# Experts of a routed feed-forward: 128-row products plus pairs of 64-row tiles in place of two 96-row products

### Which function is being tuned?

```python
xf = x.reshape(-1, D)                              # 592 x 192
scores, idx = jax.lax.top_k(xf @ Wg, 2)
weights = softmax(scores)
out = zeros((N, D))
for k in range(2):
    # buf[e, c]: the token in place c of expert e, N where the place is empty
    xg = xpad[buf]                                 # 8 x 88 x 192
    h = einsum('ecd,edh->ech', xg, W1)             # W1: 8 x 192 x 1024
    act = h[..., :512] * silu(h[..., 512:])
    ye = einsum('ech,ehd->ecd', act, W2)           # W2: 8 x 512 x 192
    out = out.at[buf.reshape(-1)].add((w_buf[..., None] * ye).reshape(E * capacity, D), mode='drop')
```

### What does the change do?

The channels are cut into 128 and 64 in place of 96 and 96.

- Gather: one set of 128-row outputs for each of four quarters of the places (q0, q1: first choices, q2, q3: second choices), 40 matmuls; then the remaining 64 channels, with the first choices in partitions 0 to 63 and the second choices in 64 to 127 of one PSUM bank, 40 matmuls. The three extra rows are gathered by 40 more, after the first expert's up, at partitions 0, 32, 64 and 96 of one bank.
- The remaining channels are copied to both halves of a 128-partition tile, so that each half holds them all: VectorE copies the first choices, ScalarE the second.
- W1 is packed on the host as 128 rows of 1,536 numbers: the first 1,024 for channels 0 to 127, the other 512 with two 64-row blocks above each other. Each expert's up is 8 matmuls of 128 rows and then 8 of 64 rows, which alternate between the two halves.
- The loads are written as one unrolled loop over the experts, W1[e] and then W2[e]; before it was W1[e+1] and then W2[e].
- The scatters of an expert wait for one scatter of the expert before each, that of the other choice; odd experts begin with the second choice. Empty places have separate dump rows for even and odd experts.
- The loops of the expert stage are unrolled on all engines.

```diff
@@ -94,7 +96,7 @@
         tri = sb("tri", [P, P], BF16)
         ones = sb("ones", [P, P], BF16)
         iota = sb("iota", [P, KSLOTS], F16)
-        w1s = [sb(f"w1_{i}", [DK, 2, 2 * H]) for i in range(2)]
+        w1s = [sb(f"w1_{i}", [P, W1C]) for i in range(2)]
         w2s = [sb(f"w2_{i}", [P, HC, D]) for i in range(2)]
 
...
         flat = mix[:].rearrange("p a c n -> p (a c n)")
-        xgT = flat[0:DK + EXT, 0:2 * SLOTS].rearrange("p (k s) -> p k s", k=2)
+        xgM, xgR = (flat[:, i * SLOTS:(i + 1) * SLOTS] for i in range(2))
+        extT = flat[0:EXT, 2 * SLOTS:3 * SLOTS]
         thg = [dA[i][:, 0:4 * CAP].rearrange("p (q s) -> p q s", q=2) for i in range(2)]
         gt = [Cs[i][:, 0:4 * CAP].rearrange("p (q s) -> p q s", q=2) for i in range(2)]
         act_t = [sb(f"act{i}", [P, HC, 2 * CAP]) for i in range(2)]
...
+        def choices(e):
+
+            return (0, 1) if e % 2 == 0 else (1, 0)
...
-            def load_up(e, slot, done):
-
-                sp.wait_ge(s_hp[1], done)
-                sp.dma_start(w1s[slot][:], a["W1"][bass.ds(e, 1)].rearrange("o p k h -> (o p) k h")).then_inc(s_w1[slot], 16)
-
-            def load_down(e, slot, uses):
-
-                sp.wait_ge(s_yec[slot], (uses + 1) * TOP)
-                sp.dma_start(w2s[slot][:], a["W2"][bass.ds(e, 1)].rearrange("o p k h -> (o p) k h")).then_inc(s_w2[slot], 16)
-
-            load_up(2, 0, 1)
-            with sp.Fori(0, E // 2 - 2) as j:
-                for i in range(2):
-                    load_up(j * 2 + (i + 3), 1 - i, j * 2 + (i + 2))
-                    load_down(j * 2 + (i + 2), i, j + 1)
-            load_up(E - 1, 1, E - 2)
-            for i in range(2):
-                load_down(E - 2 + i, i, E // 2 - 1)
+            for e in range(2, E):
+                sp.wait_ge(s_hp[1], e - 1)
+                sp.dma_start(w1s[e % 2][:], a["W1"][e]).then_inc(s_w1[e % 2], 16)
+                sp.wait_ge(s_yec[e % 2], TOP * (e // 2))
+                sp.dma_start(w2s[e % 2][:], a["W2"][e]).then_inc(s_w2[e % 2], 16)
 
         @block.gpsimd
         def _(pool):
...
@@ -453,18 +448,19 @@
             pool.wait_ge(s_dest, 5)
 
 
-            pool.wait_ge(s_fill, 16 * (TILES + 1))
+            pool.wait_ge(s_fill, 16 * (TILES + 2))
             for e in range(E):
-                if e > 0:
-                    pool.wait_ge(s_yst[(e - 1) % 2], 16 * TOP * ((e - 1) // 2 + 1))
-                    pool.sem_inc(s_yfree[(e - 1) % 2], 1)
-                for k in range(TOP):
-                    pool.wait_ge(s_yec[e % 2], TOP * (e // 2 + 1) + k + 1)
+                for n, k in enumerate(choices(e)):
+                    if e > 0:
+                        pool.wait_ge(s_yst[(e - 1) % 2][1 - k], 16 * ((e - 1) // 2 + 1))
+                    pool.wait_ge(s_yec[e % 2], TOP * (e // 2) + n + 1)
                     pool.indirect_dma_start(
                         out=a["out"], out_offset=bass.IndirectOffsetOnAxis(ap=destu[:, k * E + e:k * E + e + 1], axis=0),
                         in_=ye[e % 2][:, k, :], in_offset=None, compute_op=ALU.add
-                    ).then_inc(s_yst[e % 2], 16)
-            pool.wait_ge(s_yst[(E - 1) % 2], 16 * TOP * (E // 2))
+                    ).then_inc(s_yst[e % 2][k], 16)
+            for i in range(2):
+                for k in range(TOP):
+                    pool.wait_ge(s_yst[i][k], 16 * (E // 2))
 
         @block.scalar
         def _(act):
...
@@ -604,37 +600,46 @@
             for q in range(4):
                 act.wait_ge(s_g[0], q + 1)
                 cols = slice(q * SLOTS // 4, (q + 1) * SLOTS // 4)
-                nc.scalar.activation(xgT[0:DK, 0, cols], ps[0:DK, 4 + 2 * (q % 2), 0:SLOTS // 4], ACT.Copy,
+                nc.scalar.activation(xgM[:, cols], ps[:, 4 + q, 0:SLOTS // 4], ACT.Copy,
                                      scale=1.0 / SPLIT).then_inc(s_gc[0], 1)
 
-            for i in range(2):
...
+            def copy_out(e):
+                i = e % 2
+                for n, k in enumerate(choices(e)):
+                    if e > 1:
+                        act.wait_ge(s_yst[i][k], 16 * (e // 2))
+                    act.wait_ge(s_ye[i], TOP * (e // 2) + n + 1)
+                    w = (k * E + e) * EXT + 1 + k
                     nc.scalar.activation(ye[i][:, k, :], ps[0:CAP, 4 + 2 * k + i, 0:D], ACT.Copy,
-                                         scale=info[:, bass.ds(j * (2 * EXT) + ((k * E + i) * EXT + 1 + k), 1)]).then_inc(s_yec[i], 1)
-
-            gate_tanh(0, 0)
-            act.wait_ge(s_info, 1)
-            nc.scalar.activation(info[:], ps[0:CAP, 6, 0:TOP * E * EXT], ACT.Copy).then_inc(s_ic, 1)
-            act.wait_ge(s_ic, 1)
-            with act.Fori(0, E // 2 - 1) as j:
-                gate_tanh(j, 1)
-                copy_out(j, 0)
-                gate_tanh(j + 1, 0)
-                copy_out(j, 1)
-            gate_tanh(E // 2 - 1, 1)
-            copy_out(E // 2 - 1, 0)
-            copy_out(E // 2 - 1, 1)
+                                         scale=info[:, w:w + 1]).then_inc(s_yec[i], 1)
+
+            for pair in range(2):
+                act.wait_ge(s_g[1], pair + 1)
+                cols = slice((2 + pair) * SLOTS // 4, (3 + pair) * SLOTS // 4)
+                for half in range(2):
+                    nc.scalar.activation(xgR[half * REST:(half + 1) * REST, cols], ps[REST:P, 2 + pair, 0:SLOTS // 4], ACT.Copy,
+                                         scale=1.0 / SPLIT).then_inc(s_gc[2], 1)
+            gate_tanh(0)
+            act.wait_ge(s_ep, 1)
+            for q in range(4):
+                nc.scalar.activation(extT[:, q * SLOTS // 4:(q + 1) * SLOTS // 4], ps[32 * q:32 * q + EXT, 5, 0:SLOTS // 4],
+                                     ACT.Copy, scale=1.0 / SPLIT).then_inc(s_ec, 1)
+            for e in range(1, E):
+                gate_tanh(e)
+                if e == 1:
+                    act.wait_ge(s_info, 1)
+                    nc.scalar.activation(info[:], ps[0:CAP, 7, 0:TOP * E * EXT], ACT.Copy).then_inc(s_ic, 1)
+                    act.wait_ge(s_ic, 1)
+                copy_out(e - 1)
+            copy_out(E - 1)
 
         @block.vector
...
-            for q in range(4):
-                dve.wait_ge(s_g[1], q + 1)
-                cols = slice(q * SLOTS // 4, (q + 1) * SLOTS // 4)
-                V.tensor_scalar(xgT[:, 1, cols], ps[0:DK + EXT, 5 + 2 * (q % 2), 0:SLOTS // 4], 1.0 / SPLIT, None,
-                                ALU.mult).then_inc(s_gc[1], 1)
+            for pair in range(2):
+                dve.wait_ge(s_g[1], pair + 1)
+                cols = slice(pair * SLOTS // 4, (pair + 1) * SLOTS // 4)
+                for half in range(2):
+                    V.tensor_scalar(xgR[half * REST:(half + 1) * REST, cols], ps[0:REST, 2 + pair, 0:SLOTS // 4],
+                                    1.0 / SPLIT, None, ALU.mult).then_inc(s_gc[1], 1)
...
@@ -1122,70 +1127,83 @@
             keep_warm(8, 3)
             pe.wait_ge(s_xl, 1)
 
-            for q, k in ((0, 0), (1, 0), (0, 1), (1, 1), (2, 0), (2, 1), (3, 0), (3, 1)):
-                if q == 0 and k == 1:
-                    pe.wait_ge(s_ext, 4)
-                if q >= 2:
-                    pe.wait_ge(s_gc[k], q - 1)
-                width = DK + k * EXT
+            def gather(out, q, rows, t, part):
+                return mm(out, part[:, t, rows], disp[:, t, q * SLOTS // 4:(q + 1) * SLOTS // 4],
+                          start=t == 0 and part is xhi, stop=t == TILES - 1 and part is xlo)
+
+            for q in range(4):
                 for t in range(TILES):
                     pe.wait_ge(s_disp, t + 1 if q < 2 else TILES + t + 1)
                     for part in (xhi, xlo):
-                        last = mm(ps[0:width, 4 + 2 * (q % 2) + k, 0:SLOTS // 4], part[:, t, k * DK:k * DK + width],
-                                  disp[:, t, q * SLOTS // 4:(q + 1) * SLOTS // 4], start=t == 0 and part is xhi,
-                                  stop=t == TILES - 1 and part is xlo)
-                last.then_inc(s_g[k], 1)
-            for k in range(2):
-                pe.wait_ge(s_gc[k], 3)
-
-            for i in range(2):
-                pe.sem_inc(s_ye[i], TOP)
-
-            def up(j, i):
-
-                pe.wait_ge(s_w1[i], j * 16 + 16)
+                        last = gather(ps[:, 4 + q, 0:SLOTS // 4], q, slice(0, P), t, part)
+                last.then_inc(s_g[0], 1)
+            for pair in range(2):
+                for t in range(TILES):
+                    for part in (xhi, xlo):
+                        for k in range(TOP):
+                            last = gather(ps[k * REST:(k + 1) * REST, 2 + pair, 0:SLOTS // 4], 2 * k + pair, slice(P, D), t, part)
+                last.then_inc(s_g[1], 1)
+
+            def up(e):
+                i = e % 2
+                pe.wait_ge(s_w1[i], 16 * (e // 2 + 1))
+                mine = lambda x: x.rearrange("p (k e c) -> p e k c", k=TOP, e=E)[:, e]
```

(143 more changed lines are left out.)

### What does the profiler show before the change?

One profiled execution on the slowest core, in us unless ns is written; L12 is line 12 of the kernel. 1 busy time (PEld: TensorE's weight loads), 2 busy tenths in 40 slices (PEclk: granted clock), 3 DMA queues, 4 the chain that ended last, 5 costly groups with the idle time before them and its releaser, 6 DMA issues.

```text
span 275.8 us, 3640 instructions
## 1 busy us (share of the span) xinstructions
PE 231.4 (84%) x1216; PEld 162.8 (59%) x1237; DVE 163.5 (59%) x264; ACT 116.9 (42%) x207; POOL 135.2 (49%) x113
## 2 busy tenths in 40 slices
PE   8998889648878778787887789978999999999940
PEld 4944546215544445444454357744889999999930
DVE  0097498976999978999689771647513233333300
ACT  0101489564676747777476664021112222221210
POOL 3022009225879859998689983120001253433453
PEclk9999999577999999999999999999999999999985
DMA  7999400000000000000000000020004577774322
GB/s 249 345 228 260 117 1 0 0 1 0 2 0 0 1 0 2 0 1 0 1 2 0 0 0 2 0 66 1 2 0 106 140 179 186 169 186 104 77 22 20
DMA packets 8892, 17.05 MB, mean 62 GB/s; under 512 B 2366, under 2 KB 5870, under 8 KB 8014
## 3 DMA queue, kind: packets, MB, share of 16 engines
q1 hardware_dynamic: 4990, 14.30, 19.0%
q0 software_dynamic: 2304, 1.09, 3.6%
q10 hardware_dynamic: 1584, 1.48, 1.9%
HBM read 15.19 MB, written 1.67 MB: 61 GB/s over the span
## 4 chain that ended last, share of the span: by engine, by line
PE 57%; ACT 15%; DVE 10%; issue 7%; DMA 5%; POOL 3%; ACTq 1%; DVEq 0%; POOLq 0%
PE ps L1154 14%; PE ps L1022 12%; PE ps L1000 7%; PE ps L1168 6%; ACT dA L541 6%; ACT Cs L547 5%; PE ps L1134 4%; PE ps L917 4%; DMA kcon<-kcon_dram 3%; DVE xc L724 2%; POOL out_dram L463 2%; PE ps L1028 2%; DMA out_dram<-ye,destu 1%; PE ps L934 1%; PE ps L983 1%
## 5 line engine op out<-in xcount | busy, mean ns | idle before, releaser
L777 DVE TENSOR_TENSOR_SCAN xT<-dA,ps 128x592 f32<-128x592 f32 x36 | 48.6, 1376 | 3.1 <-issue 1.3
L547 ACT ACTIVATE Cs<-ps 128x592 f32<-128x592 f32 x48 | 31.7, 660 | 38.9 <-PE ps L1000 38.9
L463 POOL DMA_INDIRECT out_dram<-ye,destu x16 | 25.5, 1594 | 33.9 <-ACT ye L623 22.5
L406 POOL TENSOR_TENSOR xT<-xT,Cs 128x592 f32<-128x592 f32 x24 | 35.1, 1482 | 12.5 <-issue 9.7
L406 POOL TENSOR_TENSOR hc<-xT,Cs 128x592 f32<-128x592 f32 x24 | 34.4, 1434 | 12.5 <-DVE xT L777 12.4
L1154 PE MATMUL ps<-mix,w 96*128 (+1 forms) x256 | 39.7, 313 | 0.3 <-DVEq L897 0.3
L1154 PEld LDWEIGHTS ps<-mix,w 96*128 96x128 f32 x256 | 38.5, 190 | 0.7 <-issue 0.6
L768 DVE TENSOR_TENSOR ps<-mix,ps 128x592 f32<-128x592 f32 x36 | 27.0, 770 | 9.5 <-PE ps L1000 9.3
L917 PE MATMUL ps<-idle 128*128 128x512 bf16 x103 | 30.5, 422 | 2.4 <-DVE idle L643 1.2
L902 DVE SCALAR_TENSOR_TENSOR Cs<-dA,ps 128x352 f32<-128x352 f32 x16 | 8.3, 521 | 38.8 <-ACT dA L616 38.8
L1000 PE MATMUL ps<-cparts,sel 96*128 96x512 bf16 x96 | 20.4, 294 | 12.7 <-ACT Cs L547 10.3
(11 more groups left out here) (172 smaller groups left out, 316.6 us busy)
## 6 DMA issues: line engine op xcount, KB each, us to landing
w<-W_dram SPq DMA_DIRECT2D x8, 768.0 KB, 5.4
w<-W_dram SPq DMA_DIRECT2D x8, 384.0 KB, 3.3
xT<-xT_dram SPq DMA_DIRECT2D x6, 320.0 KB, 4.9
sel<-sel_dram SPq DMA_DIRECT2D x1, 1152.0 KB, 15.8
tokW<-tokW_dram ACTq DMA_DIRECT2D x6, 96.0 KB, 5.4
base<-base_dram SPq DMA_DIRECT2D x1, 480.0 KB, 8.2
w<-w_dram ACTq DMA_DIRECT2D x1, 438.0 KB, 13.7
out_dram<-h SPq DMA_DIRECT2D x4, 96.0 KB
```

What stands on the lines that cost most here:

```text
L406: nc.gpsimd.tensor_tensor(hc[j], hs[j], Cs[j][:], ALU.mult).then_inc(s_hc[j], 1)
L463: pool.indirect_dma_start(out=a["out"], out_offset=bass.IndirectOffsetOnAxis(ap=destu[:, k * E + e:k * E + e + 1], axis=0), in_=ye[e % 2][ ...
L547: nc.scalar.activation(Cs[j][:], across(COPIED), ACT.Copy).then_inc(s_Cs[j], 1)
L777: V.tensor_tensor_scan(hs[j], decayed, driven, 0.0, ALU.mult, ALU.add).then_inc(s_scan[j], 1)
```

### What were the times without the change?

| what | value |
|---|---|
| time, median of 3 | 278.11 us (277.71 to 278.97) |
| the profiled execution: time, span | 277.69 us, 275.8 us |
| TensorE matmul busy | 231.4 us (84% of the span) |
| VectorE, ScalarE, GpSimd busy | 163.5, 116.9, 135.2 us |
| gather, first matmul to last (chain) | 192.39 to 204.46 us |
| experts on TensorE (chain) | 204.76 to about 262.4 us |
| each indirect scatter: GpSimd busy; issue to landing | 1.59 us; 3.7 us median |
| last two scatters begin; end of the span | 268.28 and 270.16 us; 275.8 us |
| granted TensorE clock, 180 to 260 us | 1.00 of full speed |

### What was expected?

TensorE was taken to bound the kernel's end: gather -3.0, eight ups -9.5, extras +2, so -10.5 us; scatters about -2, late W1 some +3, paired tiles' weight loads perhaps +1. Forecast 269.5 us, range 265 to 274 us.

### Did it help?

New time over old: 0.9707, so faster.

The changed kernel takes 269.03 us (median, 268.56 to 271.96) where the kernel before takes 278.38 us (277.71 to 278.97): a ratio of 0.9707, 95% interval 0.9659 to 0.9756. The profiled executions' spans are 267.0 and 275.8 us, and the granted TensorE clock is 1.00 of full speed from 192 to 256 us in both.

The account below looks back on a forecast made before the run.

Parts of the forecast that it names:

- an earlier place of the kernel before: Stretch where two 64-row matmuls start 0.01 us apart and eight take 1.17 us, read as showing that such tiles run side by side.
- TensorE bounds the end, at the rate of full-width slots: From 192.4 us on TensorE is busy without a break; gather falls from 80 slots to 60, 12.07 to about 9.0 us.
- Eight ups: Each expert's up stage on TensorE falls from 16 slots to 12, 4.78 to 3.6 us; -9.5 us over eight.
- the weights of paired tiles: Weight loads of the paired 64-row tiles on TensorE may add 1 us.
- Downs: Each expert's down on TensorE, after its up: 2.60 us before the change, with no change counted in the sum.
- The gather of the extras: New on TensorE after the first expert: 40 thin matmuls in four column groups, estimated at 2 us.
- The load of W1 behind W2: SyncE's weight loads: W1[e+1] lands in 6 to 7.5 us behind W2[e], returning 0.3 to 1 us per expert, some 3 us.
- The scatters that wait only for the scatter two before them: Last scatters, after TensorE's end: the shorter wait saves about 2 us of 13.4 us.
- The strongest way to the other side: Pairs and thin matmuls don't overlap: ups stay 4.78 us, extras cost 5.9, W1 later, kernel 282 us; chance of slower 0.04.

### Why was the prediction right, and which of its terms were off?

The main cause of the gain is that two 64-row matmuls on the two halves of TensorE run at the same time. With both tiles of each of the experts' pairs put on the same half, at the same count and size of matmuls, the pair stage took 2.58 us where it took 1.39, and the kernel 278.3 us, as slow as before the change. The changed kernel takes 269.03 us where the kernel before takes 278.38. The gather's narrow tiles, 64 columns wide and side by side too, were not put on one half in any run; its 80 matmuls took 9.19 us where 80 wide ones took 12.07. The prediction of 269.5 us, in a range of 265 to 274, was right in the time and in this mechanism, which it read from an earlier place of the kernel before, where two 64-row matmuls started 0.01 us apart. The Trainium skill states in "TensorE: Matmul & The Clock Gate", section Part 3 (Packing small matmuls), that matmuls on tiles at different positions of the array run concurrently. This case's traces agree, with 1.39 us against 2.58.

Its terms, one by one:

- TensorE bounds the end, at the rate of full-width slots: right. The gather went from 12.07 to 9.19 us; the forecast was 9.0. Sixty slots of 0.151 us (12.07 us / 80) make 9.05; the rest is about one break, for the loading of weights stands idle for 0.29 us where the 64-column tiles begin.
- Eight ups, forecast to fall by 9.5 us to 3.6 us each, with up to 1 us more for the weights of paired tiles, for which no row stood: mis-sized. They fell by 8.0 us, to 3.78 each. Not the number of weight loads, which is twice that of 128-row matmuls in the same time, but the change of the tile's rows is what costs: the weight loads break off for 0.20 us on the way into the 64-row pairs and again on the way out. Four slots of 0.298 us (2.39 us / 8) and one break make the 1.39 us of a pair stage.
- Downs, forecast to stay at 2.60 us: missed. Seven of them took 2.77 us, since they follow the pairs (the first one the 3-row transposes), which cost 1.2 us. Together with the ups the breaks cost some 2.8 us. With two more changes of tile per expert the up took 4.18 us in place of 3.78, which shows the price of one, 0.2 us. The kernel before had a sign of it: its one up behind the 3-row transposes took 4.97 us, the later ones 4.78. The Trainium skill states in "TensorEngine Tiling (Array Packing)", section Key Properties, that a change of the tiling mode drains TensorE. The 0.20 us for which the weight loads stand idle agree with it.
- The gather of the extras, estimated at 2 us: it took 1.59, 40 thin matmuls in little more than the time of ten wide ones (1.51 us).
- The load of W1 behind W2, forecast to cost some 3 us, spread over the experts: the late load did cost time, but 2.0 us, and in one wait. W1 landed in 5.0 us (median) and not in 6 to 7.5, and 5.7 us were left for it, so most experts just got their weights in time; one of them waited 1.7 us, after a load of 7.3 us, and its up began 0.3 us slower. The estimate was built on 5.4 and 3.3 us for loads that run alone, but these are medians over loads of which most ran beside scatters and each other. Alone, W1 took 5.2 us before and takes 4.3 as it is packed now. With the old order of the loads, W1 goes out 9.3 us ahead of the same up; the wait was gone and the kernel took 267.75 us.
- The scatters that wait only for the scatter two before them, forecast at 2 us: right in size, from a wrong base. The prediction counted 13.4 us after TensorE's end; TensorE in fact ended at 265.0 us and the rest was 10.8 us. It became 8.5 us. With the old waits alone put back into the changed kernel it was 11.5 us.

So the time was hit partly by luck, because the misses cancel: ups and downs came out about 1.7 us worse than forecast (weights' 1 us counted), the late loads 1 us better, extras, gather and end 0.9 us better.

The strongest way to the other side, that pairs and thin matmuls don't overlap and the kernel takes 282 us, did not happen. The run that forced it on the experts' pairs alone, at 278.3 us, shows that without their overlap the rest of the change gains nothing. The 282 us don't come out of their terms: 5.9 us for the extras, 3 for W1 and -2 at the end make 285 us from 278.1, and 282 only if the gather is still 3.0 us shorter, which needs the overlap too.

### What carries over to other kernels?

When a contraction leaves a remainder, cut it as full 128 rows and 64-row tiles in pairs on the two halves, and count TensorE's time in slots: two 96-row products cost two slots, this cut one and a half. Do all products of one tile shape before the next, since each change cost 0.2 us here. When a stage gets shorter, look at what its loads are queued behind: here a rewritten loop put W1 behind a wait for something else, which left it 5.7 us in place of 9.3, and one slow load then gave back 1.7 us of the gain in the trace (1.3 us in the time).

### What did the runs show that was not expected?

The scatters landed in 3.7 us (median) in the kernel before, in 4.7 us when W1, W2 and a scatter were started by the same copied output, and in 3.6 us again with W1 sent out earlier. In the changed kernel those of the first five experts, which began within about 2 us of both loads, took 4.6 to 6.4 us, and the last four, with no load beside them, 3.4 to 3.6. So it is the transfers under way at the same time that go with slower scatters. And paired 64-row matmuls in full precision kept the rate of single 128-row ones (four pairs in 1.19 us beside the break), with twice the weight loads in the same time.
